# Two accumulations in alternation into two PSUM banks, instead of one after the other

## The chip, the core and the metric

The kernel runs on one core of a Trainium2 chip. Its time is device microseconds; three runs of the kernel before gave a median of 720.27 us (720.01 to 720.71). The profile comes from one execution of 720.12 us. The engines are named as in the profile: PE is TensorE (PEld its weight loads), DVE is VectorE, ACT is ScalarE, POOL is GpSimd, SP is SyncE, which here issues most DMAs.

## The reference

The input is 8192 tokens of 512 features. What is computed, cut to what matters:

```python
xn = layernorm(x)
z  = sigmoid(xn @ W_z + b_z)                 # W_zf and W_zs side by side: 512 x 512
ht = xn @ W_h + b_h                          # likewise 512 x 512
h  = scan over tokens: h[t] = (1 - z[t]) * h[t-1] + z[t] * ht[t]
attn = sigmoid(h @ W_g + b_g) * h            # W_g: 512 x 512
ffn  = square(relu(xn @ Ws1)) @ Ws2          # 512 -> 256 -> 512
out  = x + attn + ffn
# a routed part of eight experts counts only for a token whose first softmax weight truncates to 1
```

The kernel bounds the routed part with a small test of the routing weights and does that part in a branch at the end only if the bound asks for it.

## The kernel before, in words

The tokens go through in 16 tiles of 512. Features lie on the 128 partitions, in four chunks (K = 4), and tokens along the free axis, so that the recurrence is a scan along a row. Every matrix is split into a high part, rounded to the type `float32r` that the matmuls take, and a low part, the rest; one product of a chunk is three matmuls (high by high, low by high, high by low) for each of the four chunks of the contraction. These 12 matmuls of 128 x 512 accumulate into one PSUM bank (helper `three`, L772 to L780). The second FFN product contracts over two chunks only, and has 6.

A tile has 18 such products, called units, in this order on PE: z and h of chunk 0, 1, 2, 3 (units 0 to 7), the first FFN product of its two chunks (units 8 and 9, FFN1), then the four gate products and the four second FFN products mixed (units 10 to 17). That makes 192 matmuls a tile. Six banks (`pj0` to `pj5`) are used in turn: unit u writes bank u mod 6. Each unit adds 1 to the semaphore `products_done` when its last matmul is through, and PE waits before a unit until the unit that had the bank six places earlier was read.

ACT reads z's bank twice (sigmoid for z at L395, sigmoid of the negative for a = 1 - z at L396), then makes the high part of the h of the chunk before (`h_hi`, L448). DVE reads h's bank (`zh`, L575), makes the low part of the chunk before (`h_lo`, L558), then scans (L588). After the last chunk ACT reads FFN1's first bank (`relu`, L414), makes `h_hi` of chunk 3, reads FFN1's second bank, and makes the high parts of the hidden values (`hidT_hi`, L375). DVE multiplies each relu with its bank (`hid`, L604), makes `h_lo` of chunk 3 between the two, turns the first quarter of the next tile's x (L488), and makes the low parts of the hidden values (`hidT_lo`, L531). The first gate product waits, before each of its four contraction steps, for `h_lo` of that chunk (`h_lo_ready`); its fourth step, the tenth matmul, waits for chunk 3. The first out product waits for both `hidT_lo` (`hid_lo_ready`).

Every engine works its own instructions in the order in which they are written; there is no planner. Tile 0 and tile 15 are written out, tiles 1 to 14 are a loop of two tiles a turn. In tile 0 the weights are still being split: ACT makes a chunk's high part (L361), DVE its low part (L520 for z, h, gate and second FFN weights), z before h, and PE waits for each chunk (`w_ready`). Chunk 0 of tile 0 is done in two halves of 256 tokens.

Of the kernel before, what the change touches and what calls it, by code (L numbers as in the profile page):

```python
# [18 lines left out]
def minlstm_gated_moe_kernel(  # L19
# [26 lines left out]
    K = D // P  # L46
    KF = F // P
# [18 lines left out]
    with ctx:  # L66
# [3 lines left out]
        def sem(name):  # L70
# [6 lines left out]
        wz_hi, wz_lo = sb("wz_hi", [P, K, D], F32R), sb("wz_lo", [P, K, D], F32R)  # L77
        wh_hi, wh_lo = sb("wh_hi", [P, K, D], F32R), sb("wh_lo", [P, K, D], F32R)
        wg_hi, wg_lo = sb("wg_hi", [P, K, D], F32R), sb("wg_lo", [P, K, D], F32R)

        w1_hi, w1_lo = sb("w1_hi", [P, K, F], F32R), sb("w1_lo", [P, K, F], F32R)
        w2_hi, w2_lo = sb("w2_hi", [P, KF, D], F32R), sb("w2_lo", [P, KF, D], F32R)
        xT_hi, xT_lo = sb("xT_hi", [P, K, TOK], F32R), sb("xT_lo", [P, K, TOK], F32R)
# [15 lines left out]
        z = sb("z", [P, 2, TOK])  # L99
        a = sb("a", [P, 2, TOK])  # L100
        zh = sb("zh", [P, 2, TOK])
        h = sb("h", [P, K, TOK])
# [36 lines left out]
        w_ready = {n: sem(f"w_ready_{n}") for n in W}  # L139
# [6 lines left out]
        xn_ready, xT_ready, xT_hi_ready, xT_lo_ready = (  # L146
            sem(n) for n in ("xn_ready", "xT_ready", "xT_hi_ready", "xT_lo_ready"))

        hid_hi_ready, hid_lo_ready = sem("hid_hi_ready"), sem("hid_lo_ready")
        products_done = sem("products_done")  # L150
        z_a_ready, zh_ready, scan_done = sem("z_a_ready"), sem("zh_ready"), sem("scan_done")
# [12 lines left out]
        Z_H, FFN1 = 0, 2 * K  # L164
# [6 lines left out]
        def pj_bank(u):  # L171
            return pj[u % NPJ]

        def reached(eng, semaphore, value):

            if not (isinstance(value, int) and value <= 0):
                eng.wait_ge(semaphore, value)
# [27 lines left out]
        def columns(w, k, m):  # L205

            return w[:, k, m * P:(m + 1) * P]
# [563 lines left out]
        def _(pe):  # L771
            def three(dst, pairs, hook=None):  # L772

                for i, (s_hi, s_lo, m_hi, m_lo) in enumerate(pairs):
                    if hook:
                        hook(i)
                    for j, (st, mv) in enumerate(((s_hi, m_hi), (s_lo, m_hi), (s_hi, m_lo))):
                        end = i == len(pairs) - 1 and j == 2
                        mm = pe.matmul(dst, st, mv, start=(i == 0 and j == 0), stop=end)  # L779
                return mm  # L780

            def keep_busy(n):

                for _ in range(n):
                    pe.transpose(tp[0][:, 0:P], ident[:, :], ident[:, :])

            def one_tile(t, parity, last=False):
                first = isinstance(t, int) and t == 0


                for c in range(K):
                    for kind, (n, whi, wlo) in enumerate((("z", wz_hi, wz_lo), ("h", wh_hi, wh_lo))):
                        u = 2 * c + kind
                        if first and c == 0:
                            continue
                        if u in (0, 2, 4, 5):
                            reached(pe, sum_ready, K * t - {0: 3, 2: 2, 4: 1, 5: 0}[u])
                        elif u in (1, 3):
                            reached(pe, gate_ready, K * t - {1: 1, 3: 0}[u])
                        elif u == 6:  # L800
                            pe.wait_ge(z_a_ready, 2 * (K * t) + 2)
                        else:
                            pe.wait_ge(zh_ready, K * t + 1)
                        if first:
                            pe.wait_ge(w_ready[n], c + 1)
                        three(pj_bank(u)[:, :],
                              [(columns(whi, k, c), columns(wlo, k, c), xT_hi[:, k, :], xT_lo[:, k, :]) for k in range(K)],
                              (lambda k: pe.wait_ge(xT_lo_ready, K * t + k + 1)) if u == 0 else None,
                              ).then_inc(products_done, 1)
                    if first and c == 0:  # L810
                        for half in range(2):
                            tok = slice(half * (TOK // 2), (half + 1) * (TOK // 2))
                            pe.wait_ge(xT_lo_ready, 2 * half + 2)
                            for u, n, whi, wlo in ((0, "z", wz_hi, wz_lo), (1, "h", wh_hi, wh_lo)):
                                pe.wait_ge(w_ready[n], 1)
                                mm = three(pj_bank(u)[:, tok],
                                           [(columns(whi, k, 0), columns(wlo, k, 0), xT_hi[:, k, tok], xT_lo[:, k, tok])
                                            for k in range(K)])
                                if half:
                                    mm.then_inc(products_done, 1)  # L820

                for f in range(KF):
                    if f == 0:
                        pe.wait_ge(z_a_ready, 2 * (K * t + 1) + 2)
                    else:
                        pe.wait_ge(zh_ready, K * t + 2)
                    if first:
                        pe.wait_ge(w_ready["w1"], f + 1)
                    three(pj_bank(FFN1 + f)[:, :],
                          [(columns(w1_hi, k, f), columns(w1_lo, k, f), xT_hi[:, k, :], xT_lo[:, k, :]) for k in range(K)],  # L830
                          ).then_inc(products_done, 1)
                if last:
                    pe.wait_ge(bound_step, 4)
                    pe.wait_ge(const_ready, 2)
                    pe.matmul(tp[0][0:1, 0:NE * (NE + 1)], ones[:, :], dist[:, :], start=True, stop=True).then_inc(dist_summed, 1)

                def gate_product(m, bank=None, tok=slice(0, TOK)):
                    bank = bank or pj_bank((GATE_LAST if last else GATE)[m])
                    if first:
                        pe.wait_ge(w_ready["g"], m + 1)  # L840
                    three(bank[:, tok],
                          [(columns(wg_hi, k, m), columns(wg_lo, k, m), h_hi[:, k, tok], h_lo[:, k, tok]) for k in range(K)],
                          (lambda k: pe.wait_ge(h_lo_ready, K * t + k + 1)) if m == 0 else None,
                          ).then_inc(products_done, 1)

                def out_product(m):
                    if first:
                        pe.wait_ge(w_ready["w2"], m + 1)
                    three(pj_bank((OUT_LAST if last else OUT)[m])[:, :],
                          [(columns(w2_hi, f, m), columns(w2_lo, f, m), hidT_hi[:, f, :], hidT_lo[:, f, :]) for f in range(KF)],  # L850
                          ).then_inc(products_done, 1)

                pe.wait_ge(z_a_ready, 2 * (K * t + 2) + 2)
                gate_product(0)
                if last:
                    pe.wait_ge(zh_ready, K * t + 3)
                    pe.wait_ge(hid_lo_ready, KF * t + KF)
                    out_product(0)
                    pe.wait_ge(z_a_ready, 2 * (K * t + 3) + 2)
                    gate_product(1)  # L860
                    pe.wait_ge(zh_ready, K * t + 4)
                    out_product(1)
                    pe.wait_ge(hid_ready, KF * t + 1)
                    gate_product(2)
                    pe.wait_ge(hid_ready, KF * t + 2)
                    out_product(2)
                    pe.wait_ge(gate_ready, K * t + 1)
                    out_product(3)
                    pe.wait_ge(sum_ready, K * t + 1)
                    gate_product(3, last_bank(0), half_tokens(0))  # L870
                    pe.wait_ge(bound_step, 5)
                    gate_product(3, last_bank(1), half_tokens(1))
                    return

                pe.wait_ge(zh_ready, K * t + 3)
                gate_product(1)
                pe.wait_ge(z_a_ready, 2 * (K * t + 3) + 2)
                pe.wait_ge(hid_lo_ready, KF * t + KF)
                out_product(0)
                pe.wait_ge(zh_ready, K * t + 4)  # L880
                gate_product(2)
                pe.wait_ge(hid_ready, KF * t + 1)
                out_product(1)
                pe.wait_ge(hid_ready, KF * t + 2)
                gate_product(3)
                pe.wait_ge(gate_ready, K * t + 1)
                out_product(2)
                pe.wait_ge(gate_ready, K * t + 2)
                out_product(3)
# [75 lines left out]
```

## Time and profile before

| | |
|---|---|
| median of three runs | 720.27 us |
| profiled execution: its time | 720.12 us |
| profiled execution: span from first to last instruction | 718.3 us |
| PE busy | 707.8 us (99%) |
| DVE, ACT busy | 530.4 us (74%), 241.2 us (34%) |
| weight loads (PEld) busy | 587.4 us (82%) |
| chain of work that ended last: share on PE | 95% |

PE is busy nearly all the time and holds the chain that ended last. A matmul's record lasts about 0.39 us, but consecutive ones start 0.23 us apart: they overlap, and it is the distance from start to start that makes the time. A weight load is recorded when the matmul before its own starts. DVE and ACT have idle time, which costs nothing as long as what PE waits for comes in time.

### The profile page before, as it was taken

The numbers are of one execution on the slowest core, as the hardware profiler recorded it, in microseconds if no ns is written. First come the engines' busy times: TensorE is split into PE (matmuls) and PEld (weight loads), VectorE is DVE, ScalarE is ACT, GpSimd is POOL, SyncE is SP. The second block draws the span as 40 slices with busy tenths as digits, with TensorE's granted clock in tenths as the row PEclk, the third lists the DMA queues.
The fourth block names the chain that finished last, engine by engine and source line by source line (L and its number), as shares of the span: only waits on it lengthen the run. The fifth ranks groups of instructions, "written<-read, shape, count | busy, mean of one in ns | idle before, by whom it ended". The sixth has DMA issues, their size and how long they took to land.

```text
span 718.3 us, 9919 instructions
## 1 busy us (share of the span) xinstructions
PE 707.8 (99%) x3182; PEld 587.4 (82%) x3182; DVE 530.4 (74%) x893; ACT 241.2 (34%) x404; POOL 24.2 (3%) x38
## 2 busy tenths in 40 slices
PE   8999999999999999999999999999999999999995
PEld 8788888888888888888888888888888888888875
DVE  5898677776768768677786777767687686777665
ACT  3542323423233342333333233232333324233321
POOL 4000000000000000000000000000000000000000
PEclk9999999999999999999999999999999999999998
DMA  8925415253251633416254162542526344160502
GB/s 259 183 88 113 112 34 137 75 121 113 54 121 58 135 99 88 107 41 149 82 117 117 28 139 66 124 110 62 113 58 139 95 96 114 33 146 19 118 1 60
DMA packets 115136, 70.49 MB, mean 98 GB/s; under 512 B 7345, under 2 KB 106161, under 8 KB 115121
## 3 DMA queue, kind: packets, MB, share of 16 engines
q1 hardware_dynamic: 112432, 68.20, 39.4%
q10 hardware_dynamic: 2528, 2.10, 0.9%
q8 instruction: 8, 0.13, 0.1%
q14 instruction: 8, 0.06, 0.0%
q0 software_dynamic: 160, 0.01, 0.0%
HBM read 37.77 MB, written 16.78 MB: 76 GB/s over the span
## 4 chain that ended last, share of the span: by engine, by line
PE 95%; DVE 1%; ACT 0%; issue 0%; DVEq 0%
PE pj L779 95%; DVE stats L459 0%; DVE h L588 0%; DVE yT L656 0%; DVE y L659 0%; DVE y L627 0%; DVE gate L621 0%; DVE gate L615 0%; DVE gate L654 0%; ACT gate L429 0%; DVE y L647 0%; DVE y L633 0%; DVE yT L645 0%; DVE wz_lo L520 0%; DVE mean_rstd L469 0%
## 5 line engine op out<-in xcount | busy, mean ns | idle before, releaser
L575 DVE SCALAR_TENSOR_TENSOR zh<-pj,bias,z 128x512 f32<-128x512 f32 x64 | 48.1, 751 | 104.5 <-PE pj L779 95.2
L395 ACT ACTIVATE z<-pj,bias 128x512 f32<-128x512 f32 x64 | 44.0, 688 | 236.0 <-PE pj L779 236.0
L779 PE MATMUL pj<-xT_hi,wz_hi 128*128 128x512 f32 (+1 forms) x260 | 100.6, 387 | 0.3 <-DVE wz_lo L520 0.3
L779 PE MATMUL pj<-xT_hi,wz_lo 128*128 128x512 f32 (+1 forms) x260 | 100.3, 386 | 0.0
L779 PE MATMUL pj<-xT_hi,wh_hi 128*128 128x512 f32 (+1 forms) x260 | 100.3, 386 | 0.0
L779 PE MATMUL pj<-xT_lo,wz_hi 128*128 128x512 f32 (+1 forms) x260 | 100.3, 386 | 0.0
L779 PE MATMUL pj<-xT_hi,wh_lo 128*128 128x512 f32 (+1 forms) x260 | 100.3, 386 | 0.0
L779 PE MATMUL pj<-xT_lo,wh_hi 128*128 128x512 f32 (+1 forms) x260 | 100.3, 386 | 0.0
L779 PE MATMUL pj<-h_hi,wg_hi 128*128 128x512 f32 (+1 forms) x256 | 99.3, 388 | 0.0
L779 PE MATMUL pj<-h_lo,wg_hi 128*128 128x512 f32 (+1 forms) x256 | 99.2, 387 | 0.0
L779 PE MATMUL pj<-h_hi,wg_lo 128*128 128x512 f32 (+1 forms) x256 | 99.2, 387 | 0.0
L429 ACT ACTIVATE gate<-pj,bias 128x512 f32<-128x512 f32 x63 | 43.4, 688 | 126.7 <-PE pj L779 126.7
L588 DVE TENSOR_TENSOR_SCAN h<-a,h,zh 128x512 f32<-128x512 f32 x60 | 76.8, 1281 | 0.5
L615 DVE TENSOR_TENSOR gate<-gate,h 128x512 f32<-128x512 f32 x63 | 42.9, 681 | 34.6 <-ACT gate L429 34.6
L779 PEld LDWEIGHTS pj<-xT_hi,wz_hi 128*128 128x128 f32 x260 | 48.8, 188 | 10.7 <-DVE wz_lo L520 0.8
L779 PEld LDWEIGHTS pj<-xT_hi,wh_hi 128*128 128x128 f32 x260 | 48.9, 188 | 9.9
L779 PEld LDWEIGHTS pj<-xT_lo,wz_hi 128*128 128x128 f32 x260 | 48.8, 188 | 9.8
L779 PEld LDWEIGHTS pj<-xT_lo,wh_hi 128*128 128x128 f32 x260 | 48.8, 188 | 9.8
L779 PEld LDWEIGHTS pj<-xT_hi,wz_lo 128*128 128x128 f32 x260 | 48.9, 188 | 9.8
L779 PEld LDWEIGHTS pj<-xT_hi,wh_lo 128*128 128x128 f32 x260 | 48.8, 188 | 9.8
L779 PEld LDWEIGHTS pj<-h_hi,wg_lo 128*128 128x128 f32 x256 | 48.1, 188 | 9.9
L779 PEld LDWEIGHTS pj<-h_lo,wg_hi 128*128 128x128 f32 x256 | 48.1, 188 | 9.8
(94 smaller groups left out, 1119.7 us busy)
## 6 DMA issues: line engine op xcount, KB each, us to landing
x_q<-in_L_attn_x_dram SPq DMA_DIRECT2D x64, 256.0 KB, 5.2
x_tok<-in_L_attn_x_dram SPq DMA_DIRECT2D x15, 1024.0 KB, 5.3
xn_q<-x_tok SPq DMA_DIRECT2D x240, 64.0 KB, 2.1
out_dram<-y SPq DMA_DIRECT2D x60, 256.0 KB, 4.2
gate<-in_L_attn_W_g_dram SPq DMA_DIRECT2D x4, 256.0 KB, 8.3
x_tok<-in_L_attn_x_dram SPq DMA_DIRECT2D x2, 256.0 KB, 4.0
x_tok<-in_L_attn_x_dram ACTq DMA_DIRECT2D x2, 256.0 KB, 4.4
hid<-in_L_ffn_Ws_dram SPq DMA_DIRECT2D x4, 128.0 KB, 5.9
```

What stands on the lines that cost most here:

```text
L395: act.activation(z[:, c % 2, :], u[:, :], ACT.Sigmoid, bias=bias[:, c:c + 1]).then_inc(z_a_ready, 1)
L429: act.activation(gate[:, m, :], pj_bank((GATE_LAST if last else GATE)[m])[:, :], ACT.Sigmoid, bias=bias[:, 2 * K + m:2 * K + m + 1]).then_ ...
L575: dve.scalar_tensor_tensor(zh[:, c % 2, :], pj_bank(Z_H + 2 * c + 1)[:, :], bias[:, K + c:K + c + 1], z[:, c % 2, :], ALU.add, ALU.mult).t ...
L588: dve.tensor_tensor_scan(h[:, c, :], a[:, c % 2, :], zh[:, c % 2, :], 0.0 if first else h[:, c, TOK - 1:TOK], ALU.mult, ALU.add).then_inc( ...
L615: dve.tensor_tensor(gate[:, m, :], gate[:, m, :], h[:, m, :], ALU.mult).then_inc(gated_ready, 1)
L779: mm = pe.matmul(dst, st, mv, start=(i == 0 and j == 0), stop=end)
```

## The change

In the tiles, z and h of one chunk (units 2c and 2c + 1), and the two FFN1 products (units 8 and 9), are no longer done one after the other. A new helper, `two_threes`, issues one matmul of the first and one of the second in turn, into their two banks. The matmuls are the same, and so are their number, the banks and the order of the pairs. The waits that stood before the second of a pair stand now before the first, since the two begin together; both `products_done` increments come at the end of the pair. The halved chunk 0 of tile 0, the gate products and the second FFN products stay as they were. ACT, DVE, POOL and SP have the same instructions in the same order as before.

```diff
+            def two_threes(dst_a, pairs_a, dst_b, pairs_b, hook=None):
+                for i, (pair_a, pair_b) in enumerate(zip(pairs_a, pairs_b)):
+                    if hook:
+                        hook(i)
+                    for j, (st, mv) in enumerate(((0, 2), (1, 2), (0, 3))):
+                        end = i == len(pairs_a) - 1 and j == 2
+                        mm_a = pe.matmul(dst_a, pair_a[st], pair_a[mv], start=(i == 0 and j == 0), stop=end)
+                        mm_b = pe.matmul(dst_b, pair_b[st], pair_b[mv], start=(i == 0 and j == 0), stop=end)
+                mm_a.then_inc(products_done, 1)
+                mm_b.then_inc(products_done, 1)
...
                 for c in range(K):
-                    for kind, (n, whi, wlo) in enumerate((("z", wz_hi, wz_lo), ("h", wh_hi, wh_lo))):
-                        u = 2 * c + kind
-                        if first and c == 0:
-                            continue
-                        if u in (0, 2, 4, 5):
-                            reached(pe, sum_ready, K * t - {0: 3, 2: 2, 4: 1, 5: 0}[u])
-                        elif u in (1, 3):
-                            reached(pe, gate_ready, K * t - {1: 1, 3: 0}[u])
-                        elif u == 6:
+                    if not (first and c == 0):
+                        if c < 2:
+                            reached(pe, sum_ready, K * t - (3, 2)[c])
+                            reached(pe, gate_ready, K * t - (1, 0)[c])
+                        elif c == 2:
+                            reached(pe, sum_ready, K * t)
+                        else:
                             pe.wait_ge(z_a_ready, 2 * (K * t) + 2)
-                        else:
                             pe.wait_ge(zh_ready, K * t + 1)
                         if first:
-                            pe.wait_ge(w_ready[n], c + 1)
-                        three(pj_bank(u)[:, :],
...
+                            pe.wait_ge(w_ready["z"], c + 1)
+                            pe.wait_ge(w_ready["h"], c + 1)
+                        two_threes(pj_bank(Z_H + 2 * c)[:, :], z_h_pairs(wz_hi, wz_lo, c),
+                                   pj_bank(Z_H + 2 * c + 1)[:, :], z_h_pairs(wh_hi, wh_lo, c),
...
-                for f in range(KF):
-                    if f == 0:
-                        pe.wait_ge(z_a_ready, 2 * (K * t + 1) + 2)
-                    else:
-                        pe.wait_ge(zh_ready, K * t + 2)
...
+                pe.wait_ge(z_a_ready, 2 * (K * t + 1) + 2)
+                pe.wait_ge(zh_ready, K * t + 2)
+                if first:
+                    pe.wait_ge(w_ready["w1"], KF)
...
+                two_threes(pj_bank(FFN1)[:, :], ffn1[0], pj_bank(FFN1 + 1)[:, :], ffn1[1])
```

On PE, in a tile of the loop, the end of the first FFN1 product and the start of the second (banks `pj2` and `pj3`) stood so before:

```order
L779 MATMUL pj2<-xT_hi,w1_hi 128x512
L779 MATMUL pj2<-xT_hi,w1_lo 128x512
L779 MATMUL pj2<-xT_lo,w1_hi 128x512
L779 MATMUL pj3<-xT_hi,w1_hi 128x512 [waits zh_ready]
L779 MATMUL pj3<-xT_hi,w1_lo 128x512
L779 MATMUL pj3<-xT_lo,w1_hi 128x512
```

The last matmul into `pj2`, for which ACT's first relu waits, was the twelfth of the 24. Now the 24 end like this, ahead of the first gate product (bank `pj4`):

```order
L790 MATMUL pj3<-xT_hi,w1_hi 128x512
L789 MATMUL pj2<-xT_hi,w1_lo 128x512
L790 MATMUL pj3<-xT_hi,w1_lo 128x512
L789 MATMUL pj2<-xT_lo,w1_hi 128x512
L790 MATMUL pj3<-xT_lo,w1_hi 128x512
L862 ISA
L779 MATMUL pj4<-h_hi,wg_hi 128x512 [waits h_lo_ready,z_a_ready]
```

The last matmul into `pj2` is now the 23rd of the 24, and the gate product follows one matmul later.

On PE, in tile 0, the edge between z and h of chunk 2 (banks `pj4` and `pj5`; the weights of z are waited for at the start of `pj4`) stood so before:

```order
L779 MATMUL pj4<-xT_hi,wz_hi 128x512
L779 MATMUL pj4<-xT_hi,wz_lo 128x512
L779 MATMUL pj4<-xT_lo,wz_hi 128x512
L779 MATMUL pj5<-xT_hi,wh_hi 128x512 [waits w_ready_h]
L779 MATMUL pj5<-xT_hi,wh_lo 128x512
```

and the start of chunk 2 stands so now:

```order
L790 MATMUL pj3<-xT_hi,wh_lo 128x512
L789 MATMUL pj2<-xT_lo,wz_hi 128x512
L790 MATMUL pj3<-xT_lo,wh_hi 128x512
L789 MATMUL pj4<-xT_hi,wz_hi 128x512 [waits w_ready_h,w_ready_z]
L790 MATMUL pj5<-xT_hi,wh_hi 128x512
```

The wait for h's weights has moved up by twelve matmuls, to the start of the chunk.

## Rows read from the trace of the kernel before

**Rows 1.** The page: busy time by engine, and TensorE's clock by slices.
```profile
PE 707.8 (99%) x3182; PEld 587.4 (82%) x3182; DVE 530.4 (74%) x893; ACT 241.2 (34%) x404; POOL 24.2 (3%) x38
...
PEclk9999999999999999999999999999999999999998
```

**Rows 2.** The waits: PE's longest on another engine (total, times, longest).
```profile
PEld pj L779 <- DVE wz_lo L520: 0.8, 1, 0.8
```

**Rows 3.** The chain that ended last: start, length, what.
```profile
24.36 669.50 PE pj L779 x2952
```

**Rows 4.** Timeline, a loop tile from FFN1: start, length, engine, line, operation.
```profile
299.08 0.39 PE L779 MATMUL pj<-xT_lo,w_hi 128*128 128x512 f32 x1
...
299.58 0.60 ACT L414 ACTIVATE relu<-pj 128x512 f32<-128x512 f32 x1 [3.73 <-PE pj L779]
...
300.22 0.69 DVE L604 TENSOR_TENSOR hid<-pj,relu 128x512 f32<-128x512 f32 x1 [0.89 <-ACT relu L414]
...
300.83 0.68 DVE L558 TENSOR_TENSOR h_lo<-h,h_hi 128x512 fp32r<-128x512 f32 x1
...
301.57 0.39 PE L779 MATMUL pj<-xT_hi,w_lo 128*128 128x512 f32 x1
...
301.80 0.39 PE L779 MATMUL pj<-xT_lo,w_hi 128*128 128x512 f32 x1
...
302.02 0.39 PE L779 MATMUL pj<-h_hi,wg_hi 128*128 128x512 f32 x1
...
302.37 0.39 SPq L258 DMA_DIRECT2D x_tok<-in_L_attn_x_dram  x1
...
303.84 0.19 PEld L779 LDWEIGHTS pj<-h_hi,wg_hi 128*128 128x128 f32 x1
304.06 0.39 PE L779 MATMUL pj<-h_hi,wg_hi 128*128 128x512 f32 x1
```

**Rows 5.** Timeline, tile 0, end of chunk 1 and start of chunk 2.
```profile
23.42 0.39 PE L779 MATMUL pj<-xT_hi,wh_lo 128*128 128x512 f32 x1
...
23.62 0.68 DVE L520 TENSOR_TENSOR wz_lo<-wz_in,wz_hi 128x512 fp32r<-128x512 f32 x1
...
24.22 0.69 DVE L520 TENSOR_TENSOR wh_lo<-y,wh_hi 128x512 fp32r<-128x512 f32 x1
...
24.36 0.19 PEld L779 LDWEIGHTS pj<-xT_hi,wz_hi 128*128 128x128 f32 x1 [0.75 <-DVE wz_lo L520]
...
24.70 0.40 PE L779 MATMUL pj<-xT_hi,wz_lo 128*128 128x512 f32 x1
```

**Rows 6.** Timeline, tile 0, from chunk 1's scan to chunk 3's start.
```profile
25.49 0.68 DVE L558 TENSOR_TENSOR h_lo<-h,h_hi 128x512 fp32r<-128x512 f32 x1
...
27.41 0.69 ACT L395 ACTIVATE z<-pj,bias 128x512 f32<-128x512 f32 x1 [2.47 <-PE pj L779]
...
28.57 0.63 ACT L448 ACTIVATE h_hi<-h 128x512 fp32r<-128x512 f32 x1
...
29.70 0.69 DVE L520 TENSOR_TENSOR wh_lo<-y,wh_hi 128x512 fp32r<-128x512 f32 x1
...
29.94 0.47 PE L779 MATMUL pj<-xT_hi,wz_hi 128*128 128x512 f32 x1
```

**Rows 7.** Timeline, tile 0, from the second `hid` to the first out product.
```profile
41.73 0.69 DVE L604 TENSOR_TENSOR hid<-pj,relu 128x512 f32<-128x512 f32 x1 [1.14 <-ACT relu L414]
...
45.34 1.43 DVE L520 TENSOR_TENSOR w_lo<-w_in,w_hi 128x256 fp32r<-128x256 f32 x4
...
46.34 0.39 PE L779 MATMUL pj<-hidT_hi,w_hi 128*128 128x512 f32 x1
```

**Rows 8.** Timeline, tile 15, second `hid`, `hidT_lo`, first out product.
```profile
694.53 0.69 DVE L604 TENSOR_TENSOR hid<-pj,relu 128x512 f32<-128x512 f32 x1 [1.43 <-ACT relu L414]
...
695.63 1.27 DVE L531 TENSOR_TENSOR hidT_lo<-hid,hidT_hi 128x512 fp32r<-128x512 f32 x2
...
697.04 0.47 PE L779 MATMUL pj<-hidT_hi,w_hi 128*128 128x512 f32 x1
```

More of the change, by code:

```diff
@@ L788, in one_tile, with z_h_pairs @@
                 first = isinstance(t, int) and t == 0
+                def z_h_pairs(whi, wlo, c):
+                    return [(columns(whi, k, c), columns(wlo, k, c), xT_hi[:, k, :], xT_lo[:, k, :]) for k in range(K)]
                 for c in range(K):
-                    for kind, (n, whi, wlo) in enumerate((("z", wz_hi, wz_lo), ("h", wh_hi, wh_lo))):
-                        u = 2 * c + kind
-                        if first and c == 0:
-                            continue
-                        if u in (0, 2, 4, 5):
-                            reached(pe, sum_ready, K * t - {0: 3, 2: 2, 4: 1, 5: 0}[u])
-                        elif u in (1, 3):
-                            reached(pe, gate_ready, K * t - {1: 1, 3: 0}[u])
-                        elif u == 6:
+                    if not (first and c == 0):
[5 more added lines that the diff above has]
+                        else:
                             pe.wait_ge(z_a_ready, 2 * (K * t) + 2)
-                        else:
                             pe.wait_ge(zh_ready, K * t + 1)
                         if first:
-                            pe.wait_ge(w_ready[n], c + 1)
-                        three(pj_bank(u)[:, :],
-                              [(columns(whi, k, c), columns(wlo, k, c), xT_hi[:, k, :], xT_lo[:, k, :]) for k in range(K)],
-                              (lambda k: pe.wait_ge(xT_lo_ready, K * t + k + 1)) if u == 0 else None,
-                              ).then_inc(products_done, 1)
+                            pe.wait_ge(w_ready["z"], c + 1)
+                            pe.wait_ge(w_ready["h"], c + 1)
+                        two_threes(pj_bank(Z_H + 2 * c)[:, :], z_h_pairs(wz_hi, wz_lo, c),
+                                   pj_bank(Z_H + 2 * c + 1)[:, :], z_h_pairs(wh_hi, wh_lo, c),
+                                   (lambda k: pe.wait_ge(xT_lo_ready, K * t + k + 1)) if c == 0 else None)
                     if first and c == 0:
@@ L820, in one_tile @@
                                     mm.then_inc(products_done, 1)
-                for f in range(KF):
-                    if f == 0:
-                        pe.wait_ge(z_a_ready, 2 * (K * t + 1) + 2)
-                    else:
-                        pe.wait_ge(zh_ready, K * t + 2)
[L827 to L831, printed above, removed]
+                pe.wait_ge(z_a_ready, 2 * (K * t + 1) + 2)
+                pe.wait_ge(zh_ready, K * t + 2)
+                if first:
+                    pe.wait_ge(w_ready["w1"], KF)
+                ffn1 = [[(columns(w1_hi, k, f), columns(w1_lo, k, f), xT_hi[:, k, :], xT_lo[:, k, :]) for k in range(K)]
+                        for f in range(KF)]
+                two_threes(pj_bank(FFN1)[:, :], ffn1[0], pj_bank(FFN1 + 1)[:, :], ffn1[1])
                 if last:
```

## The prediction, made before the changed kernel ran

> **What bounds the kernel now.** I read the page first: PE is busy 99% of the span, and the granted clock is 0.9 or more of full speed in every slice but the last [rows 1]. Then the waits: PE's longest wait on another engine is one of 0.8 us in tile 0 [rows 2]. Then the chain that ended last: one piece of 669.50 us is nothing but 2952 matmuls of PE, 226.8 ns each [rows 3]. So in the tiles the time is the number of matmuls by the distance between their starts, plus whatever PE waits; all else is hidden. Last the timeline of a loop tile: two neighbours in one bank start 0.23 us apart (301.57, 301.80), and so do two on either side of a change of bank (301.80, 302.02) [rows 4]. The reader should look there at what becomes ready just in time for PE: a tile has room on PE only if nothing comes later.
>
> **The change, part by part.** The count of matmuls does not change. Of the 3072 in the tiles, 1896 are now alternated: 120 in each of 15 tiles, 96 in tile 0 (chunk 0 stays as it is).
>
> Distance from start to start: a change of bank costs and saves nothing in rows 4, so I take 0. The ends: at 2.4 GHz, the full clock of [rows 1], 512 columns take 213 ns, so at most 13 ns of 226.8 could go; on the other side no bank change in the trace cost more, and I leave 1 ns, which the rounding of these rows could hide. Times 1896: -25 to +1.9 us.
>
> What moves is when the first of each pair is done: 11 matmuls later, 2.49 us, one matmul before the second. For z and h this makes z, a and the `h_hi` behind them late; PE needs a bank of this chunk 48 matmuls (10.9 us) after the pair, so nothing waits there. The waits moved up by 12 matmuls are for reads that end long before in the loop tiles; the reads of the tile before are the nearest, and by the trace PE waits for none.
>
> At FFN1 it matters. Loop tiles: relu starts 0.50 us after the last matmul into its bank starts (299.08, 299.58), `hid` 0.64 after that, `h_lo` of chunk 3 another 0.61 later and lasts 0.68 [rows 4]. The last matmul into that bank now takes the slot at 301.57. So relu 302.07, `hid` 302.71, `h_lo` 303.32, done 304.00. PE wakes 0.06 us after such a DVE instruction (`wz_lo` done 24.30, weight load 24.36) [rows 5]: 304.06. But the weight load for the gate product's fourth step stands at 303.84 and its matmul at 304.06 [rows 4]. After a stopped load the matmul stream resumes 0.11 us later (24.70 less one distance is 24.47, for a load at 24.36) [rows 5], so this matmul goes at 304.17 instead of 304.06: 0.11 us a tile, in 14 loop tiles 1.5 us. Behind the waiting load stands all of PE's stream, and nothing on PE can fill the gap. The ends: 0, if `h_lo` is ready 0.11 us sooner, and 0.22 a tile, if the whole lateness of the load counts: 0 to 3.1 us. I take 1.5, the value that the resumed stream of rows 5 gives.
>
> The Trainium skill (Perfetto Trace Analysis, Optimizing Tensor Performance, Matmuls) says that independent groups of matmuls should rotate through different PSUM banks so that ACT and DVE empty one bank while the next group runs. Here the trace agrees: relu at 299.58 ran under the second FFN1 product, and the change takes that cover away for FFN1's first bank. By a rule of that kind alone the term would be a whole evacuation, 0.60 us of relu a tile; the rows leave 0.11 of it, since three steps of the gate product still lie over it.
>
> The second `hid` of a loop tile moves to 303.92 (`h_lo` start and 0.60, as 23.62 and 24.22 in [rows 5]); x is turned, `hidT_lo` ends about 306.4, and the out product's load is due at 307.24 (304.06 and 15 distances, less one for its load): 0.8 us to spare. The turning of x needs the move of x that ended by 302.37, when SP went on to the next load [rows 4]. Its source, `x_tok`, is written after chunk 1's scan. That scan now follows `h_hi`, which starts 1.16 after z and lasts 0.63 [rows 6]; with 0.05 of handshake and 0.60 of `h_lo` it comes 2.44 after z, that is 2.21 after the time at which `zh` used to start, where it used to come two DVE operations, about 1.3, after. So x moves by about 0.9 us to 303.3, and DVE wants it at 304.5: hidden.
>
> Tile 0: chunk 2 must now wait for h's weights as well, done at 24.91, so the load goes from 24.36 to 24.97 [rows 5]. Chunk 3's are split after chunk 1's scan. z of chunk 2 started at 27.41, 0.45 after the last matmul into its bank (24.47 and 11 distances); so z of chunk 1 now starts 0.45 after the matmul at 23.42, at 23.87 [rows 5, 6]. Its `h_hi` ends at 23.87 + 1.16 + 0.63 = 25.66, so `h_lo` starts at 25.71 instead of 25.49, and everything behind it 0.22 later: `wh_lo` for chunk 3 ends at 30.61, and load and matmul come at 30.67 instead of 29.94 [rows 6]: 0.73 us late in all, the first delay contained. Then FFN1. In a written-out tile relu starts equally late after either bank, so the first relu now starts one matmul (0.23) before the old second, and the second `hid` comes 0.61 + 0.60 behind the first: 0.98 after its old place. In tile 0 that is 41.73 + 0.73 + 0.98 = 43.44. The low parts of the second FFN weights begin 3.61 later, the first of four takes 0.36 (1.43 by 4), so they are ready at 47.41; load 47.47, matmul 47.58 instead of 46.34 [rows 7]: **1.24 us** for tile 0, all of it.
>
> Tile 15: the first out product already waited for `hidT_lo` (done 696.90, matmul 697.04) [rows 8]. The second `hid` and all behind it are 0.98 late, and so is PE: **0.98 us**. The rest of the kernel follows PE and only shifts.
>
> Sum: 1.24 + 1.5 + 0.98 = 3.7 us. The profiled execution took 720.12 us, 1.8 more than its span of 718.3; its 723.8 becomes **724.0 us** with the 0.15 by which the median of the runs is above it.
>
> **The rivals.**
> The alternation itself makes matmuls start closer, and the kernel gets faster. The mechanism would be an idle time of the array between two matmuls into one bank; its place the 1896 matmuls, its price 1.9 us for each ns, and it decides from 2 ns on (3.7 by 1896); all 13 ns would give about 699 us. For it: in the trace only every 6th or 12th neighbour changes bank. Against it: those that do have the same 0.23.
> [...]
>
> No stall in the loop tiles: if relu starts 0.11 us sooner than 302.07, or the load is not what the stop holds up. Then 1.24 + 0.98 remain: 722.5 us. For it: the margin is a tenth of a microsecond. Against it: the distances in this chain repeat from tile to tile.
>
> The second chain is late too: `hidT_lo` or the moved x misses the out product, for instance by half a microsecond a tile, if x lands after 304.5 + 0.8 and not at 303.3. 14 by 0.5 more, 731 us. For it: DVE has two more steps in a row after relu. Against it: 0.8 us to spare.
>
> PE's pauses pull the clock down. At the lower level (1.2 GHz) the alternated matmuls would take up to twice 226.8 ns, so up to 1896 by 0.23, 430 us, more. Against it: the weight loads stood still for 0.75 us in tile 0, and the slices there show full clock [rows 1, 5]. The Trainium skill (TensorE: Matmul & The Clock Gate, A second HAM failure mode: psum-queue depth-cycling) tells of a kernel whose cycling through PSUM banks made the clock swing; here banks already change 18 times a tile with the clock full.
>
> **How the numbers follow.** Forecast 0.70; no stall in the loop 0.15; second chain 0.07; closer matmuls 0.06; clock 0.02. The likeliest case has 723 to 725.6 for itself (stall of 0.05 to 0.22 a tile). The range goes down to 722.0, which takes in the no-stall case, and up to 726.0; beyond lie the faster case, the lower clock and most of the second chain, some 0.15. About 0.2%, 1.4 us, is what a measurement can tell from no change: faster 0.06, from the first rival; within it 0.08, the low edge of the no-stall case and a gain of 1 to 3 ns; slower 0.86.
>
> **What would show it.** In the changed profile PE's distance should still be 0.23 us among alternated matmuls. A gap of about 0.1 us should stand in each loop tile before the tenth matmul of the first gate product, released by `h_lo` (L558); in tile 0 loads should wait for `wh_lo` and for the second FFN weights (L520), in tile 15 the first out product for `hidT_lo` (L531). ACT's wait for z and the first relu should be longer and the one for the second relu gone. I am wrong if the distance itself moves, if the loop tiles show no gap, or if the gap stands before another product.

## The result and the profile after

| | before | after |
|---|---|---|
| median, four runs each on one chip | 720.19 us (720.01 to 720.71) | 724.65 us (724.54 to 724.91) |
| profiled execution: time, span | 720.12, 718.3 us | 724.54, 722.7 us |
| mean granted TensorE clock, share of full | 0.997 | 0.999 |

The changed kernel is slower by 4.46 us; the ratio of the times is 1.0062, with a 95% interval of 1.0047 to 1.0077. The prediction of 724.0 us and its range of 722.0 to 726.0 hold.

On the page of the changed kernel, busy time and TensorE's clock answer to [rows 1]:

```profile
PE 711.5 (98%) x3182; PEld 587.3 (81%) x3182; DVE 532.4 (74%) x893; ACT 236.2 (33%) x404; POOL 24.2 (3%) x38
...
PEclk9999999999999999999999999999999999999999
...
PE 93%; DVE 3%; issue 0%; ACT 0%; DVEq 0%
```

Each engine works as many instructions as before. The clock stays at 0.9 or more of full speed in all 40 slices. The third line is the chain that ended last, by engine: 3% of it is now on DVE, against 1% before. The 8 us more lie in tiles 0 and 15, where PE now waits longer for DVE; in the loop tiles the chain stays on PE, and their loss is hidden inside its pieces (below).

The waits say where (engine and line that waited, releaser: us in total, times, longest). These answer to [rows 2]. The 0.8 us there is the longest of PE's waits on another engine in the tiles; ahead of them, while the first x is turned, the same list had longer ones (up to 1.6 us, L896), which [rows 2] and the prediction leave out:

```profile
ACT z L395 <- PE pj L789: 284.3, 63, 6.8
ACT relu L414 <- PE pj L789: 57.5, 16, 3.7
...
PEld pj L779 <- DVE h_lo L558: 3.8, 15, 0.3
...
PEld pj L789 <- DVE wz_lo L520: 1.4, 1, 1.4
PE pj L789 <- DVE wh_lo L520: 1.0, 1, 1.0
PE pj L779 <- DVE hidT_lo L531: 1.0, 1, 1.0
...
PE pj L779 <- DVE w_lo L520: 0.3, 1, 0.3
```

ACT's rows are the largest and cost nothing: ACT has time. What costs are PE's rows shown here, all of DVE's making: `h_lo` 15 times by about 0.25 (in tile 0 and in each of the 14 loop tiles), the split of chunk 2's weights in tile 0 (`wz_lo`, `wh_lo`), the second FFN weights (`w_lo`) once, and `hidT_lo` once.

A loop tile after the change (timeline: start, length, engine, line, operation, idle time before it and releaser). It answers to [rows 4]:

```profile
303.96 0.39 PE L789 MATMUL pj<-xT_lo,w_hi 128*128 128x512 f32 x1
...
304.42 0.39 PE L779 MATMUL pj<-h_hi,wg_hi 128*128 128x512 f32 x1
...
304.47 0.60 ACT L414 ACTIVATE relu<-pj 128x512 f32<-128x512 f32 x1 [3.73 <-PE pj L789]
...
305.10 0.69 DVE L604 TENSOR_TENSOR hid<-pj,relu 128x512 f32<-128x512 f32 x1 [2.45 <-ACT relu L414]
...
305.71 0.39 SPq L258 DMA_DIRECT2D x_tok<-in_L_attn_x_dram  x1
305.71 0.68 DVE L558 TENSOR_TENSOR h_lo<-h,h_hi 128x512 fp32r<-128x512 f32 x1
...
306.44 0.19 PEld L779 LDWEIGHTS pj<-h_hi,wg_hi 128*128 128x128 f32 x1 [0.25 <-DVE h_lo L558]
306.45 0.49 PE L779 MATMUL pj<-h_hi,wg_hi 128*128 128x512 f32 x1
...
306.78 0.39 PE L779 MATMUL pj<-h_hi,wg_lo 128*128 128x512 f32 x1
...
307.24 0.40 PE L779 MATMUL pj<-h_hi,wg_hi 128*128 128x512 f32 x1
307.48 0.39 PE L779 MATMUL pj<-h_hi,wg_lo 128*128 128x512 f32 x1
```

Read it from 303.96, the last matmul into the first FFN1 bank: relu 0.51 behind, `hid` 0.63 behind that, `h_lo` of chunk 3 0.61 behind, done at 306.39. The fourth step's weight load goes at 306.44. It was due at 306.23, when the matmul before it starts (304.42 and eight distances). The row of the stopped matmul begins with its load, at 306.45, so the loss is seen one row on: 0.33 us to the next start in place of 0.23, 0.10 lost. From 307.24 to 307.48 it is once more 0.24 instead of 0.227.

The chain that ended last (start, length, what) has no single piece of 669.50 us any more [rows 3]. In time order:

```profile
304.58 16.45 PE pj L779 x72
...
348.22 16.45 PE pj L779 x72
...
697.24 0.61 ACT relu L414
697.86 0.69 DVE hid L604
698.55 0.60 DVE h_lo L558
699.15 0.60 DVE hid L604
700.23 1.21 DVE hidT_lo L531 x2
701.58 8.42 PE pj L779 x36
```

From loop tile to loop tile it is 348.22 - 304.58 = 43.64 us; 192 matmuls by 226.7 ns are 43.52. The excess lies in the pieces of 72 matmuls from the gate product on: 16.45 us each, where 72 distances are 16.32. From the end of one piece (321.03) to the start of the next, which is where the 120 alternated matmuls lie, it is 27.19, and 120 distances are 27.20. The last six rows are tile 15: relu, two `hid` with `h_lo` between them, and, after the routing flag (L550 to L554, no row here), `hidT_lo` now carry the chain, and PE waits for them [rows 8]. In tile 0, these rows answer to [rows 5 to 7]: PE's first matmul of 256 columns, the starts of chunks 2 and 3 (25.20, 30.90), and FFN1 to the first out product:

```profile
12.74 0.37 PE L779 MATMUL pj<-xT_hi,wz_hi 128*128 128x256 f32 x1
...
24.40 0.69 DVE L520 TENSOR_TENSOR wh_lo<-y,wh_hi 128x512 fp32r<-128x512 f32 x1
...
25.20 0.19 PEld L789 LDWEIGHTS pj<-xT_hi,wz_hi 128*128 128x128 f32 x1 [1.42 <-DVE wz_lo L520]
...
30.90 0.47 PE L789 MATMUL pj<-xT_hi,wz_hi 128*128 128x512 f32 x1
...
41.88 0.60 ACT L414 ACTIVATE relu<-pj 128x512 f32<-128x512 f32 x1 [1.58 <-PE pj L789]
...
42.58 0.69 DVE L604 TENSOR_TENSOR hid<-pj,relu 128x512 f32<-128x512 f32 x1 [1.31 <-ACT relu L414]
...
43.78 0.68 DVE L604 TENSOR_TENSOR hid<-pj,relu 128x512 f32<-128x512 f32 x1
...
47.38 1.43 DVE L520 TENSOR_TENSOR w_lo<-w_in,w_hi 128x256 fp32r<-128x256 f32 x4
...
47.95 0.47 PE L779 MATMUL pj<-hidT_hi,w_hi 128*128 128x512 f32 x1 [0.33 <-DVE w_lo L520]
```

**Where the 4.46 us are.** The spans of the two profiled executions differ by 4.43. I followed the start of the first gate product from tile to tile in both traces, each from its own first 256-column matmul (12.74 here, 12.56 before). PE is 1.55 us later at the first gate product of tile 1, then 0.126 to 0.140 later with every one of the 14 loop tiles (1.83 together), and 0.93 later through tile 15: 4.31 at the last matmul. The end of the kernel is 4.25 later, counted from the same matmul. The other 0.18 lies ahead of it, where the change touches nothing; in the executions of this study that matmul starts anywhere between 12.5 and 13.2 us.

### The profile page after: what moved, and what is told of

Same layout as the page of the kernel before. It is cut to its first block, busy times and chain, and to the rows that moved or that the text cites. A ratio compares the mean times of both kernels' runs of the same rounds, so it can differ in the third digit from the quotient of the medians.

```text
span 722.7 us, 9965 instructions
## 1 busy us (share of the span) xinstructions
PE 711.5 (98%) x3182; PEld 587.3 (81%) x3182; DVE 532.4 (74%) x893; ACT 236.2 (33%) x404; POOL 24.2 (3%) x38
## 4 chain that ended last, share of the span: by engine, by line
PE 93%; DVE 3%; issue 0%; ACT 0%; DVEq 0%
PE pj L779 35%; PE pj L789 29%; PE pj L790 29%; DVE hid L604 0%; DVE stats L459 0%; DVE hidT_lo L531 0%; DVE h L588 0%; ACT relu L414 0%; DVE wg_lo L520 0%; DVE yT L656 0%; DVE h_lo L558 0%; DVE y L659 0%; DVE y L627 0%; DVE gate L621 0%; DVE gate L615 0%
## 5 line engine op out<-in xcount | busy, mean ns | idle before, releaser
L395 ACT ACTIVATE z<-pj,bias 128x512 f32<-128x512 f32 x64 | 44.0, 687 | 286.9 <-PE pj L789 284.3
L779 PE MATMUL pj<-h_hi,wg_hi 128*128 128x512 f32 (+1 forms) x256 | 101.0, 394 | 0.0
L789 PE MATMUL pj<-xT_hi,wz_hi 128*128 128x512 f32 x252 | 98.2, 390 | 1.0 <-DVE wh_lo L520 1.0
L790 PE MATMUL pj<-xT_hi,wh_hi 128*128 128x512 f32 x252 | 98.0, 389 | 0.0
L789 PE MATMUL pj<-xT_hi,wz_lo 128*128 128x512 f32 x252 | 98.0, 389 | 0.0
L790 PE MATMUL pj<-xT_hi,wh_lo 128*128 128x512 f32 x252 | 98.0, 389 | 0.0
L789 PE MATMUL pj<-xT_lo,wz_hi 128*128 128x512 f32 x252 | 98.0, 389 | 0.0
L790 PE MATMUL pj<-xT_lo,wh_hi 128*128 128x512 f32 x252 | 98.0, 389 | 0.0
L779 PEld LDWEIGHTS pj<-h_hi,wg_hi 128*128 128x128 f32 x256 | 48.0, 188 | 13.2 <-DVE h_lo L558 3.8
L789 PEld LDWEIGHTS pj<-xT_hi,wz_hi 128*128 128x128 f32 x252 | 47.3, 188 | 11.5 <-DVE wz_lo L520 1.4
L789 PEld LDWEIGHTS pj<-xT_hi,wz_lo 128*128 128x128 f32 x252 | 47.3, 188 | 9.8
```

Source lines behind the costliest of these rows:

```text
L395: act.activation(z[:, c % 2, :], u[:, :], ACT.Sigmoid, bias=bias[:, c:c + 1]).then_inc(z_a_ready, 1)
L789: mm_a = pe.matmul(dst_a, pair_a[st], pair_a[mv], start=(i == 0 and j == 0), stop=end)
L790: mm_b = pe.matmul(dst_b, pair_b[st], pair_b[mv], start=(i == 0 and j == 0), stop=end)
```

## The experiments

The theory of the prediction: alternation itself neither costs nor saves on PE; the time goes where the first of a pair becomes ready late, at FFN1 in every tile and at z and h in tile 0 alone. The rivals put the cost, or a gain, into the alternation. Beside the first four experiments, before ran at 720.21 us.

**One pair at a time.** The first kernel keeps z and h in alternation and does FFN1 as before.

```diff
-                two_threes(pj_bank(FFN1)[:, :], ffn1[0], pj_bank(FFN1 + 1)[:, :], ffn1[1])
+                for f in range(KF):
...
+                    three(pj_bank(FFN1 + f)[:, :],
```

> z and h of a chunk alternate as in the changed kernel, the two FFN1 products run one after the other as before (1512 of the 1896 alternated matmuls remain). Theory (only lateness costs): no gap in the loop tiles, nothing in tile 15; in tile 0 the waits for h's weights remain, +0.8 us by the place of the first gate product in the changed trace: about 721.0 us. Rival (alternation itself makes each matmul dearer): 1512/1896 of the measured 4.5 us, +3.6 us: about 723.8 us.

Measured: 720.94 us (720.84 to 721.25), ratio 1.0010 (1.0001 to 1.0019). Its waits have no row of `h_lo`, and its loop tiles are 43.52 us apart in the chain, as 192 matmuls by 226.7 ns are. First its waits of PE, then two pieces of its chain (start, length, what), one tile apart:

```profile
PEld pj L789 <- DVE wz_lo L520: 1.4, 1, 1.4
PE pj L789 <- DVE wh_lo L520: 1.0, 1, 1.0
```
```profile
36.34 21.76 PE pj L779 x96
...
79.86 21.76 PE pj L779 x96
```

So 1512 matmuls in alternation cost nothing in the loop. What is left, 0.7 us, is tile 0: its trace is 0.81 late at tile 0's first gate product and 0.84 at the end.

The second kernel does the reverse: only FFN1 is in alternation. Against the changed kernel:

```diff
-                        two_threes(pj_bank(Z_H + 2 * c)[:, :], z_h_pairs(wz_hi, wz_lo, c),
+                        three(pj_bank(u)[:, :],
```

> Only the two FFN1 products alternate (384 matmuls); z and h run one after the other as before. Theory: a gap of 0.13 us before the fourth step of the first gate product in each of 14 loop tiles (1.8 us), about 0.9 us in tile 15, about 0.6 us in tile 0 (second FFN weights): +3.3 us, about 723.5 us. Rival (alternation itself): 384/1896 of 4.5 us, +0.9 us, about 721.1 us.

Measured: 724.06 us (723.9 to 724.5), ratio 1.0052 (1.0039 to 1.0066), 0.6 above what was expected. PE's waits in it:

```profile
PEld pj L779 <- DVE h_lo L558: 3.8, 15, 0.3
PE pj L779 <- DVE hidT_lo L531: 1.0, 1, 1.0
...
PE pj L779 <- DVE w_lo L520: 0.3, 1, 0.3
```

PE's waits on `h_lo`, `hidT_lo` and `w_lo` are those of the changed kernel, to the tenth; the loop loses 2.07 us, tile 0 0.73, tile 15 0.98, 3.78 in all. Each of the three is above what was expected, the loop most, 0.27. The profiled execution is the slowest of the five (724.5); 0.6 us of its span is a late first matmul (13.16), which the 3.78 do not contain. Of the two parts, the pair of 24 matmuls at FFN1 holds nearly all of the cost, and the pairs of 96 in z and h hold only tile 0's.

**Is it `h_lo` behind relu and `hid`?** On the changed kernel, the parts of chunk 3 go ahead of relu on ACT and of `hid` on DVE. They need nothing of FFN1, so the late bank no longer stands in front of them.

```diff
+                hi_part(t, K - 1)
                 for f in range(KF):
...
-                    if f == 0:
-                        hi_part(t, K - 1)
...
+                lo_part(t, K - 1)
                 for f in range(KF):
...
-                    if f == 0:
-                        lo_part(t, K - 1)
```

> The changed kernel with one move on ACT and DVE: h_hi and h_lo of chunk 3 go ahead of the first relu and the first hid instead of behind them. All 1896 matmuls still alternate. Theory: h_lo is done before FFN1 ends, so the loop tiles' gap goes (-1.8 us); tile 15's second hid comes 0.6 us sooner, so that 0.3 of its 0.9 us stay; tile 0 keeps 0.8 us: +1.2 us, about 721.4 us. Rival (the gap is only where a slower stream shows): the time stays near 724.6 us.

Measured: 721.31 us (721.13 to 721.54), ratio 1.0015 (1.0006 to 1.0024). Its timeline in a loop tile follows. `h_lo` is now ready before relu starts, and the fourth step (305.11) is nine distances of 0.227 behind the first (303.07). Of PE's waits, `h_lo` is gone, those of chunk 2's weights stand as they were, and the one for `hidT_lo` is 0.4 us, not 1.0:

```profile
302.01 0.69 DVE L557 TENSOR_TENSOR h_lo<-h,h_hi 128x512 fp32r<-128x512 f32 x1 [0.70 <-ACT h_hi L447]
...
303.07 0.39 PE L777 MATMUL pj<-h_hi,wg_hi 128*128 128x512 f32 x1
...
303.13 1.09 ACT L415 ACTIVATE relu<-pj 128x512 f32<-128x512 f32 x2 [1.15 <-PE pj L787]
...
305.11 0.39 PE L777 MATMUL pj<-h_hi,wg_hi 128*128 128x512 f32 x1
```
```profile
PE pj L777 <- DVE hidT_lo L530: 0.4, 1, 0.4
```

The matmuls are in the same order as in the changed kernel, and 3.3 us of its 4.46 are gone, so alternation at FFN1 costs nothing by itself. The loop loses nothing here; 0.84 remains in tile 0 (the weights of chunks 2 and 3) and 0.38 in tile 15.

**A lead for the first of each pair.** The first product starts one contraction step (three matmuls) ahead of the second, and the second's waits go back in front of its own first matmul. From the second step on the two alternate as before.

```diff
-                for i, (pair_a, pair_b) in enumerate(zip(pairs_a, pairs_b)):
+                for i in range(n + 1):
...
+                    if i == 1 and before_b:
+                        before_b()
+                    for j in range(3):
+                        if i < n:
+                            mm_a = one(dst_a, pairs_a, i, j)
+                        if i == n - 1 and j == 2:
+                            mm_a.then_inc(products_done, 1)
+                        if i:
+                            mm_b = one(dst_b, pairs_b, i - 1, j)
```

> The pairs alternate with a lead: the first product of a pair starts one contraction step (3 matmuls, 0.68 us) ahead of the second, so it ends 0.68 us before it would in the changed kernel, and the second's waits stand where it starts. Theory: 0.68 us is more than the 0.2 us by which h_lo is late and more than the 0.6 us between the weights of z and h, so the loop gaps and tile 0's waits go; tile 15 keeps 0.2 to 0.3 us: about 720.5 us, no change from before. Rival (alternation itself costs): 18 of 24 matmuls still alternate, +3.4 us, about 723.6 us. Rival (alternation itself gains, hidden in the changed kernel by the gaps): clearly below 720 us.

Measured: 720.64 us (720.5 to 720.9), ratio 1.0006 (0.9997 to 1.0015): no difference to before that can be told. Two pieces of its chain, and then its longest wait of PE on DVE:

```profile
275.17 27.20 PE pj L789 x120
302.37 16.32 PE pj L779 x72
```
```profile
PEld pj L789 <- DVE wz_lo L520: 0.8, 1, 0.8
```

The first row is the answer to the rival of closer matmuls: the 120 matmuls of a tile's five pairs, three quarters of them alternated one by one, take 27.20 us, 226.7 ns each, as the 72 that are not alternated do (16.32). PE's wait in tile 0 is back at 0.8 us, as before [rows 2]; the loop loses nothing, and of the 0.39 by which the last instruction is late, 0.34 is tile 15's. Three matmuls of lead, 0.68 us, are enough to cover a load that came 0.21 late.

**One step too many between relu and `h_lo`.** If PE waits for DVE's steps one after the other, then a further `hid` ahead of `h_lo` must show in full.

```diff
-                    if f == 0:
+                    if f == KF - 1:
                         lo_part(t, K - 1)
```

> The changed kernel with h_lo of chunk 3 moved behind the second hid on DVE: the suspected wait made longer by a known amount. Theory (PE waits for the chain relu, hid, h_lo): h_lo ends 2.94 us after the first relu starts instead of 1.93, so the gap in a loop tile grows from 0.13 to about 1.1 us, 14 us in all; tile 0 adds some 0.4 us, tile 15 nothing, since there hidT_lo decides: about 738.7 us. Rival (the gap is not set by this chain): about 724.7 us.

Measured: 739.25 us (739.19 to 739.33) against 720.25 for before beside it, ratio 1.0264 (1.0249 to 1.0280). Its timeline in a loop tile:

```profile
311.34 0.69 DVE L604 TENSOR_TENSOR hid<-pj,relu 128x512 f32<-128x512 f32 x1 [0.31 <-ACT relu L414]
311.95 0.68 DVE L558 TENSOR_TENSOR h_lo<-h,h_hi 128x512 fp32r<-128x512 f32 x1
...
312.69 0.19 PEld L779 LDWEIGHTS pj<-h_hi,wg_hi 128*128 128x128 f32 x1 [1.25 <-DVE h_lo L558]
```

A loop tile now loses 1.13 us, where the changed kernel loses 0.13: once the margin is used up, all that is added ahead of `h_lo` is PE's. The load waits 1.25 in place of 0.25; of that further 1.00, 0.61 is the second `hid` (311.34 to 311.95), 0.31 its wait for the second relu, and 0.08 the end of the first `hid` (0.69 long), under which the next step otherwise starts (0.61 from start to start). The expectation missed tile 15: nothing was expected there, and it lost 0.44 more than in the changed kernel. There too the second `hid` waited for its relu (0.32), and that put `hidT_lo` off.

**The edges, on the kernel before.** The same reading shows where PE waited in the tiles before the change: for chunk 2's weights in tile 0 [rows 2, 5] and for `hidT_lo` in tile 15 [rows 8]. This kernel is before, with the low parts of z's and h's weights for chunks 2 and 3 moved ahead of work for tile 1 on DVE, and the routing flag moved behind `hidT_lo`.

```diff
-                    if first and c < 3:
-                        split_lo("z", c + 1)
-                        split_lo("h", c + 1)
+                    if first and c == 0:
+                        split_lo("z", 1)
+                        split_lo("h", 1)
...
+                        if first:
+                            split_lo("z", 2)
+                            split_lo("h", 2)
                         ln_stats(t + 1)
...
+                            if first:
+                                split_lo("z", 3)
+                                split_lo("h", 3)
                             ln_apply(t + 1)
...
-                if last:
-                    routing_flag()
...
                         hid_lo_part(t, f)
+                    routing_flag()
```

> The kernel before, no alternation, with DVE's order mended where PE still waits: in tile 0 the low parts of z's and h's weights for chunk 2 ahead of the statistics and for chunk 3 ahead of the normalisation, in tile 15 the routing flag behind hidT_lo. Theory (PE's waits at the edges are all that is left of lateness): 0.5 + 0.1 us in tile 0 and 0.3 us in tile 15 go: about 719.4 us. Rival (something else is late there next, such as x's move behind the later normalisation): no change, 720.2 us.

Measured: 719.28 us (719.03 to 719.62) against 720.25 for before beside it, ratio 0.9987 (0.9978 to 0.9996). The chain is one piece from the start of tile 0 to tile 15, broken there only by two small matmuls of the routing test:

```profile
12.85 680.43 PE pj L783 x3024
693.28 0.22 PE tp L839 x2
693.50 11.12 PE pj L783 x48
```

Of all kernels here this is the fastest, by 0.97 us against before: PE gains 0.63 in tile 0 and, at the last matmul, 0.31 in tile 15.

## Why the prediction was right, step by step

The mechanism and its places are the predicted ones. Of the three terms of the sum two came out too small, by 0.31 and 0.33 us, and the third 0.05 too large at most, so 724.0 against 724.65 is not the work of errors that cancel.

**Distance from start to start: 0 taken, 0 found.** In the changed kernel 2888 of the distances between its 3108 tile matmuls are 226 or 227 ns, and before 3002. The 120 alternated matmuls of a loop tile settle it (27.2 us in the changed kernel and in the fourth experiment), and with it the first rival: its place, the 1896 matmuls, gives nothing back.

**Loop tiles: 0.11 a tile taken, 0.13 found; 1.5 against 1.83 us.** Each step stands in the trace with the predicted distance: relu 0.51 behind the matmul (0.50 taken), `hid` 0.63 (0.64), `h_lo` 0.61 (0.61), load 0.05 (0.06). The load is 0.21 late. The stream was taken to resume 0.11 after it; it does so at first (0.10 lost), and then some of the next distances are 0.23 to 0.24, which makes 0.13. The first and third experiments show that it is this chain and nothing else: without the pair at FFN1, or with `h_lo` ahead of it, the loop loses nothing; the fifth lengthens the chain and the loss together. That takes away the rival without a stall. The Trainium skill (Perfetto Trace Analysis, Optimizing Tensor Performance, Matmuls) wants independent groups in different banks so that one is emptied while the next runs. The trace agrees, and adds a size: two groups side by side end together, and three matmuls of lead (0.68 us) give back all the cover that the loop needs.

**Tile 0: 1.24 taken, 1.55 found.** This term of the sum was sized too small, by 0.31 us. Against the first matmul, the second `hid` stands 0.16 later than predicted (43.78 less 0.18, against 43.44): `hid` follows relu by 0.70 here, where 0.64 is the loop's distance, and PE comes to FFN1 0.08 later than the 0.73 worked out for z and h (0.05 of it stands already at the start of chunk 3). The first `w_lo` took 0.43 where a quarter of 1.43 was taken: 0.07. The last 0.08 I did not separate; it stands where PE's distances are longer behind its stops. The order of events is the predicted one: the wait for `wh_lo` at chunk 2 (done at 25.09, load at 25.20; the profile puts the load's wait down to `wz_lo` and the matmul's to `wh_lo`), chunk 3 later (30.90), then the second FFN weights (47.95). The halves agree: alone, z and h cost 0.81 in this tile and FFN1 0.73, 1.54 together.

**Tile 15: 0.98 taken, 0.98 found** at the out product from which PE waits for `hidT_lo`, 0.93 at the last matmul. The chain's last rows show it, relu to `hidT_lo`, as written.

**What was taken as hidden.** x's move ended 0.94 later against PE (SP goes on at 305.71, 1.29 after the first gate matmul; before 302.37, 0.35 after it, [rows 4]), for 0.9 predicted, and nothing waited for it. The second chain (`hidT_lo`) is not late in the loop: the only row of PE waiting for it is tile 15's. That rival, 731 us, falls, and so does the one of the clock, whose granted mean is 0.999. The Trainium skill (TensorE: Matmul & The Clock Gate, A second HAM failure mode: psum-queue depth-cycling) tells of a kernel whose clock swung while it cycled through PSUM banks. The trace shows no such swing, with a bank change at almost every matmul of five pairs a tile.

**One sign of the prediction did not come.** ACT's wait for z did grow (284.3 us from 236.0) and the second relu's is gone (16 waits instead of 32), but the first relu waits no longer than before: 3.73 us in both timelines [rows 4]. ACT's work on the chunk before is late by the same eleven matmuls, so the idle time between did not change.

**What stays open.** 1.55 + 1.83 + 0.93 is 4.31, and the medians differ by 4.46; the difference of 0.15 is less than the start of the first matmul varies between executions (12.5 to 13.2 us). The two halves apart (0.84 and 3.78) add to 4.62, a little above the 4.25 of both; most of that lies in the loop, where FFN1 alone lost 2.07 and both together 1.83, and I did not follow it further.

## What to carry to other kernels

Putting two accumulations side by side made neither faster here, where PE's matmuls already followed one another evenly; it only made the first result as late as the second. Before doing it, follow what hangs on the first result to the next thing PE waits for, and compare the lateness (half of the pair) with the room there; where it doesn't fit, give the first a lead of one step, or move work that needs neither result ahead of it. In this kernel, 99% one engine, a gain was left at the edges: the list of that engine's waits and the longer records of its stopped matmuls (0.47 us, [rows 6, 8]) named the places, and another order on DVE there gave 0.97 us.

## What the runs showed that I had not expected

After a stop PE does not fall back to its even distance at once: in the changed loop tile, behind the load that came 0.21 us late, the starts are 0.33, twice 0.23 and then 0.24 us apart, where 0.227 is usual, so a lateness of 0.21 costs 0.13 and not 0.10. The record of a stopped matmul begins with its weight load and lasts longer (0.49 us instead of 0.39), so a stop of this kind shows in the distance of the next row and not in its own.
